# A two-point step of a Hadamard transform in place of a four-point one on TensorE, with the rest on VectorE

## What was changed

`had2` multiplies by two points of the four: each source block is multiplied with 256 columns in place of 512, blocks 0 and 1 into the first half of the bank and 2 and 3 into the second. `piece` gets two more parts (k = 4 and 5) with four more operations of 128 x 1024 that do the step left out; the result then lies in the odd quarters of `G` and in `TT`. The pieces are 11 in place of 9 for each tile, and at 4 us of planned work for each chunk they run over 24 up chunks. The turns of tiles 0 to 3, the rounding of the first down weights, two down products and the evictions between the pieces are moved to fit.

```diff
-        piece_us = (2.3, 2.3, 2.45, 2.45, 2.3, 2.3, 1.9, 1.3, 1.3)
+        piece_us = (2.3, 2.3, 2.45, 2.45, 2.45, 2.45, 2.3, 2.3, 1.9, 1.3, 1.3)
...
-            for k in range(9):
+            for k in range(11):
                 piece_plan.setdefault(34 + int(work / 4.0), []).append((t, k))
...
-            start = (40, 45, 49, 54)
+            start = (41, 47, 53, 59)
...
-            return [u - 52] if u >= 52 else []
+            if u < 56 or u >= NSTEP:
+                return []
+            return [u - 56] if u < 60 else [2 * u - 116, 2 * u - 115] \
+                if u < 64 else [u - 52]
...
-            [(0, 4), (1, 4), (0, 5), (1, 5), (0, 6), (0, 7), (1, 6), (1, 7)] + \
+            [(0, 4), (1, 4), (0, 5), (1, 5), (0, 6), (1, 6), (0, 7), (1, 7)] + \
...
                 for j in range(4):
+                    o = j // 2 * 256
                     for ts in range(2):
                         src = (hh if ts == 0 else hl)[(n0 + j) % HL]
                         mm = te.matmul(
-                            pb[b][:, :], src[:, c0:c0 + 128],
-                            hh4[:, j * 512:(j + 1) * 512],
-                            start=(j + ts == 0), stop=(j + ts == 4))
+                            pb[b][:, o:o + 256], src[:, c0:c0 + 128],
+                            hh4[:, j % 2 * 512:j % 2 * 512 + 256],
+                            start=(j % 2 + ts == 0), stop=(j % 2 + ts == 2))
...
+                def quarter(view, base, step, o):
+                    return apx(view, base + o * 256,
+                               [[step, 2], [512, 2], [1, 256]])
...
                 elif k == 4:
+                    for o, op in ((0, AX.add), (1, AX.subtract)):
+                        v_f.up(ve.tensor_tensor(
+                            quarter(g, 1024, 2048, o), quarter(TT, 0, 1024, 0),
+                            quarter(TT, 0, 1024, 1), op))
+                elif k == 5:
+                    for o, op in ((0, AX.add), (1, AX.subtract)):
+                        v_f.up(ve.tensor_tensor(
+                            quarter(TT, 0, 1024, o), quarter(g, 0, 2048, 0),
+                            quarter(g, 0, 2048, 1), op))
+                elif k == 6:
                     v_f.up(ve.tensor_reduce(tmp[:, 8:9], TT[:, :], AXL.X,
                                             AX.max, apply_absolute_value=True))
...
-            for k in range(9):
+            for k in range(11):
                 piece(4, k)
-                if k in (2, 5, 8):
-                    evict((2, 5, 8).index(k))
+                if k in (2, 6, 9):
+                    evict((2, 6, 9).index(k))
...
-            evict(11)
             wround(1, 19)
```

More of the change, by code:

```diff
@@ L1386, in piece @@
                     ve.wait_ge(a_w.sem, a_w["sgn", 1, 13])
-                if t == 4 and k == 7:
+                if t == 4 and k == 9:
                     ve.wait_ge(a_w.sem, a_w["sgn", 1, 15])
@@ L1403, in piece @@
                 elif k == 4:
+                    for o, op in ((0, AX.add), (1, AX.subtract)):
[8 more added lines that the diff above has]
+                elif k == 6:
                     v_f.up(ve.tensor_reduce(tmp[:, 8:9], TT[:, :], AXL.X,
                                             AX.max, apply_absolute_value=True))
-                elif k == 5:
-                    v_f.up(ve.tensor_reduce(tmp[:, 9:11], even, AXL.X, AX.max,
+                elif k == 7:
+                    v_f.up(ve.tensor_reduce(tmp[:, 9:11], odd, AXL.X, AX.max,
                                             apply_absolute_value=True))
-                elif k == 6:
+                elif k == 8:
                     v_f.up(ve.tensor_reduce(tmp[:, 11:12], tmp[:, 8:11],
@@ L1421, in piece @@
                                             AX.mult))
-                elif k == 7:
+                elif k == 9:
                     if t >= 1:
@@ L1425, in piece @@
                     v_f.up(ve.tensor_scalar(
-                        apx(hq16, 0, [[2048, 2], [1, 1024]]), even,
+                        apx(hq16, 1024, [[2048, 2], [1, 1024]]), odd,
                         tmp[:, 15:16], RND16, AX.mult, AX.add), ("fin", t))
@@ L1429, in piece @@
                     v_f.up(ve.tensor_scalar(
-                        apx(hq16, 1024, [[2048, 2], [1, 1024]]), tt,
+                        apx(hq16, 0, [[2048, 2], [1, 1024]]), tt,
                         tmp[:, 15:16], RND16, AX.mult, AX.add), ("q", t))
@@ L1477, in vector_prog @@
             wround(1, 15)
-            for k in range(9):
+            for k in range(11):
                 piece(4, k)
-                if k in (2, 5, 8):
-                    evict((2, 5, 8).index(k))
+                if k in (2, 6, 9):
+                    evict((2, 6, 9).index(k))
             unit(4)
-            for k in range(9):
+            for k in range(11):
                 piece(5, k)
-                if k in (1, 5, 7):
-                    evict(3 + (1, 5, 7).index(k))
+                if k in (1, 5, 9):
+                    evict(3 + (1, 5, 9).index(k))
             unit(5)
-            for k in range(9):
+            for k in range(11):
                 piece(6, k)
-                if k in (1, 5):
-                    evict(6 + (1, 5).index(k))
+                if k in (1, 4, 8):
+                    evict(6 + (1, 4, 8).index(k))
             unit(6)
-            for k in range(9):
+            for k in range(11):
                 piece(7, k)
-                if k in (1, 4, 8):
-                    evict(8 + (1, 4, 8).index(k))
+                if k in (1, 5, 9):
+                    evict(9 + (1, 5, 9).index(k))
             unit(7)
```

## The computation

```python
def hbitlinear(x, w, bits):
    xq = act_quant(fwht(x), bits)      # Walsh-Hadamard transform, 8-bit integers per token
    wq = weight_quant(w)               # ternary weights
    return jnp.einsum('bsd,fd->bsf', xq, wq)
h = hbitlinear(hidden_states, w_up, ACT_BITS)     # 2048 -> 4096
h = jnp.square(jax.nn.relu(h))
return hbitlinear(h, w_down, ACT_BITS)            # second transform: over 4096 points
```

## Where the time went without the edit

| | before |
|---|---|
| median of 2 runs | 1225.89 us (1218.96 to 1232.82) |
| profiled execution, its own time | 1214.05 us |
| its span (slowest core) | 1212.5 us |
| TensorE busy, matmuls | 1088.4 us (90%) |
| VectorE busy | 673.0 us (56%) |
| ScalarE busy | 568.6 us (47%) |
| chain that ended last | PE 53%, DMA 27%, DVE 8%, issue 6% |

### One profiled run, no edit

One profiled execution on the slowest core, in us unless ns is written; L12 is line 12 of the kernel. 1 busy time (PEld: TensorE's weight loads), 2 busy tenths in 40 slices (PEclk: granted clock), 3 DMA queues, 4 the chain that ended last, 5 costly groups with the idle time before them and its releaser, 6 DMA issues.

```text
span 1212.5 us, 16337 instructions; the slowest of 8 cores (1191.7 to 1212.5 us)
## 1 busy us (share of the span) xinstructions
PE 1088.4 (90%) x5700; PEld 616.4 (51%) x5743; DVE 673.0 (56%) x877; ACT 568.6 (47%) x733; POOL 106.6 (9%) x195
## 2 busy tenths in 40 slices
PE   4678978999898998999599999999999799989995
PEld 1224878999888533334344444444444345434442
DVE  2334334776620331587644447599965699936455
ACT  0000432444510334698888878477655402247532
POOL 0100101111110001110111111010000100011000
PEclk9898899999899987888799999999999899998998
DMA  9999999999899999696299998775146541266124
GB/s 284 334 336 338 333 337 305 304 297 315 270 323 345 332 342 342 235 316 224 61 331 339 329 338 298 281 256 196 48 142 228 209 173 36 95 242 254 36 104 174
DMA packets 46721, 305.59 MB, mean 252 GB/s; under 512 B 5448, under 2 KB 5704, under 8 KB 19912
## 3 DMA queue, kind: packets, MB, share of 16 engines
q0 software_dynamic: 27504, 191.38, 46.6%
q1 hardware_dynamic: 19138, 113.17, 27.0%
HBM read 287.43 MB, written 17.63 MB: 252 GB/s over the span
## 4 chain that ended last, share of the span: by engine, by line
PE 53%; DMA 27%; DVE 8%; issue 6%; SPq 3%; ACT 2%; another core or an unknown queue 1%; DVEq 0%; ACTq 0%; POOL 0%; POOLq 0%
PE pb L995 14%; DMA mem<-wdn 11%; PE pb L948 9%; PE pb L878 6%; PE pb L964 5%; DMA mem<-wk_t 5%; DMA mem<-wq 4%; PE pb L803 4%; PE pb L823 3%; DMA mem<-xr 3%; PE pb L710 3%; DMA mem<-wo 2%; SPq L475 2%; PE pb L644 2%; PE pb L690 2%
## 5 line engine op out<-in xcount | busy, mean ns | idle before, releaser
L948 PE MATMUL pb<-mem 128*128 128x512 bf16 x1003 | 229.3, 382 | 15.6 <-ACT mem L1780 7.7
L995 PE MATMUL pb<-mem 128*128 128x512 fp8e4 x1024 | 227.8, 385 | 14.0 <-ACT mem L1780 6.7
L1033 DVE TENSOR_REDUCE mem<-mem 128x1 f32<-128x1792 f32 x64 | 128.2, 2016 | 147.0 <-DMA mem<-xr 147.0
L995 PEld LDWEIGHTS pb<-mem 128*128 128x128 bf16 x1024 | 101.0, 99 | 139.1 <-issue 23.1
L948 PEld LDWEIGHTS pb<-mem 128*128 128x128 fp8e4 x1024 | 99.2, 98 | 137.7 <-issue 24.2
L1672 ACT ACTIVATE mem<-mem 128x2048 fp8e4<-128x2048 f32 x64 | 126.9, 1993 | 64.6 <-DVE mem L1225 57.2
L1652 ACT ACTIVATE mem<-mem 128x2048 f32<-128x2048 f32 (+1 forms) x64 | 121.8, 1904 | 40.0 <-DMA mem<-wdn 25.2
L964 PE MATMUL pb<-mem 128*128 128x512 bf16 x499 | 114.5, 379 | 0.7
L644 PE MATMUL pb<-mem 128*104 128x512 f32 x128 | 69.3, 692 | 40.6 <-DMA mem<-wq 40.6
L1225 DVE TENSOR_SCALAR mem<-mem 128x2048 f32<-128x2048 f32 x64 | 81.5, 1281 | 29.6 <-DMA mem<-wdn 29.0
L1354 DVE CAST mem<-mem 128x512 bf16<-128x512 f32 x64 | 27.9, 435 | 107.6 <-ACT mem L1783 95.6
(11 more groups left out here) (160 smaller groups left out, 1231.6 us busy)
## 6 DMA issues: line engine op xcount, KB each, us to landing
mem<-wdn POOLq DMA_DIRECT2D x61, 1024.0 KB, 7.7
mem<-wup POOLq DMA_DIRECT2D x57, 1024.0 KB, 15.6
mem<-xr POOLq DMA_DIRECT2D x64, 896.0 KB, 14.2
mem<-wq SPq DMA_DIRECT2D x16, 1024.0 KB, 41.0
mem<-wk_t SPq DMA_DIRECT2D x16, 1024.0 KB, 27.7
mem<-wv SPq DMA_DIRECT2D x16, 1024.0 KB, 17.7
mem<-wo SPq DMA_DIRECT2D x16, 1024.0 KB, 23.3
mem<-xw_t SPq DMA_DIRECT2D x13, 640.0 KB, 11.4
```

What stands on the lines that cost most here:

```text
L948: mm = te.matmul(pb[b][:, :], upr[m % 3][:, c0:c0 + 128], xq[h][:, cc * 512:(cc + 1) * 512], start=(cc == 0), stop=(cc == NCH - 1))
L995: mm = te.matmul(pb[b][:, :], hq[t][:, fc * 128:(fc + 1) * 128], dn[q % 2][fc // 16][:, c0:c0 + 512], start=(fc == 0), stop=(fc == NFCH - 1))
L1033: v_x.up(ve.tensor_reduce(xpart[:, j:j + 1], slots[k][:, 0:XRW], AXL.X, AX.add), ("x", j))
```

## Forecast, written ahead of the run

Loads of down weights bound the up phase until 733.8 us, TensorE until 784.7, then VectorE. Added 39.1 us, less 24.5 filled, less 8 saved, gives 6 to 7 us more, part possibly hidden: 1229 us, range 1211 to 1247.

## Measured

Slower: a run takes 3.5% more time than it did.

The changed kernel takes 1267.18 us (median of 11 runs, 1255.72 to 1284.11), beside 1229.17 us before (median of 10): ratio 1.0347, 95% interval 1.0298 to 1.0396. It is slower by 3.5%, some 42 us. In some executions, of either kernel, the cores of one die show a lower clock and the time is some per cent longer; all ratios and intervals here, and the times of experiments 5 and 6, leave these out, while the other medians hold all runs. Its profiled execution took 1257.28 us, with a span of 1255.7 us on core 2.

The account below looks back on a forecast made before the run.

Parts of the forecast that it names:

- Amounts: Transform matmuls on TensorE take 59 us less of some 117; 32 added half-size operations cost VectorE 39.1 us.
- 39.0 less 14.6, some 24.5 us, can be filled: VectorE's idle time in four stretches is 39.0 us; less 3.6 us of issue gaps each, 24.5 us absorb added work.
- only the stretch before the first piece can cash the short matmuls in, 8 us: From 733.8 to 784.7 us TensorE paces the chunks; halving the transform, a third of a chunk, saves 8 us.
- the saving can later be cashed only where VectorE has room: After 784.7 us VectorE is nearly full, so shorter matmuls help only where it has room; no size given.
- the later finish of tile 3, for which a load waits, can cost a few us: At the finish of tile 3, which comes later, a waiting load of down weights can cost a few us.
- all behind tile 7 moves along: After the finish of tile 7, rounding, signs, loads and last downs all shift by the 6 to 7 us added.
- The sum gives 6 to 7 us: At the end of tile 7's finish: 39.1 us added, less 24.5 filled, less 8 saved, is 6 to 7 us.
- took a part of it off: Over the whole kernel, part of the loss may hide, as the median before exceeds its profiled 1214.05 us; no size given.
- The strongest way to slower, 1257 us: VectorE's idle time from 880 to 960 us waits for down weights, unfillable: 39.1 less 8 us added; slower, chance 0.09.

Follow-up runs that it names:

- experiments 5 and 6: The changed kernel with the two-point step left out of tiles 4 to 7 (1233.62 and 1238.9 us), and out of tiles 0 to 3 (median 1248.02 us).

## Looking back

### Why the prediction was wrong

The main cause of the loss is that nearly all of the two-point step put on VectorE was added to the time: with the step left out of tiles 4 to 7 in the changed kernel, their stage got 19.1 us shorter, and left out of tiles 0 to 3, theirs got 16.6 us shorter, of 19.5 us of work each. The halved matmuls gave back nothing that the times can tell. With the matmuls halved alone the kernel stayed where it was (ratio to before 1.0003, 0.9964 to 1.0042) although TensorE's busy time fell from 1088.4 to 1031.7 us. With the long matmuls put back in the changed kernel the ratio was 1.0345, beside 1.0347 for the changed kernel itself.

- **Amounts: right.** The forecast had 59 us less of transform matmuls and 39.1 us more on VectorE. The matmuls went from 114.5 us (499 recorded) to 62.4 us (512), some 55 us less, and VectorE's busy time between its first piece and the end of tile 7 grew by 39.2 us. The Trainium skill, in TensorE: Matmul & The Clock Gate, section Back-to-back issue gap, gives N/2.4 + 2.5 ns as the gap of an isolated matmul, by which an estimate for 256 columns is 109 ns; the trace agrees, as the chain shows 16 of them in 1.75 us. The same section has some 131 ns for 512 columns in a stream of loads and matmuls; here 16 take 3.45 us, 216 ns each, and the measurement decides. That the moved step costs VectorE so much agrees with the Trainium skill, in VectorE: DVE Perf Modes, section The perf-mode tier table: an fp32 tensor_tensor runs in the slowest mode (2293 ns for 2048 elements), a tensor_scalar in a faster one (1227 ns). The traces have 2292 and 1281 ns.
- **The failed step: "39.0 less 14.6, some 24.5 us, can be filled".** It took idle time in four slices of VectorE's span as room, and so put only 6 to 7 us of the 39.1 at the end. None of it was filled on balance: between the first piece and the end of tile 7 VectorE idled 47.7 us before and 46.5 us after (core 0), and this stretch grew from 269.8 to 305.8 us (sums of the medians of the cores). The largest wait in that idle time, 18.5 us before and 18.0 after, was for ScalarE. In the up chunks in which a down weight is signed, VectorE's split waits for ScalarE's square, which stands behind a sign, which waits for VectorE's own rounding: 5.9 us a chunk with one sign, 7.8 with two, with the long matmuls and with the short ones. The plan put the added work elsewhere: the pieces of tiles 0 to 3 ran over up chunks 34 to 57 in place of 34 to 52, and the signs that began at chunk 52 were moved to 56 and later. That these gaps can't hold work is not shown, rather the reverse: in the kernel before, a chunk of 5.9 us held 2.8 us more of VectorE's work whenever the first step of the transform fell in it, and the wait was then 0.69 us in place of 3.47. A plan with pieces in these gaps was not run. When the ring was opened instead (signs one chunk later), the stage to the first down product got 13.7 us shorter, and VectorE then waited 20.6 us for down weights in place of 8.7; the time hardly moved (ratio to before 1.0306, interval 1.0227 to 1.0386, around the changed kernel's 1.0347).
- **That only the stretch before the first piece can cash the short matmuls in, 8 us: not confirmed.** From the first up matmul to the first piece it took 186.1 us before and 185.6 with the short matmuls alone; it took 189.4 us in the changed kernel with the long matmuls put back and 183.1 in the changed kernel itself. So 0.5 us show in the one pair and 6.3 in the other, and neither shows in the kernel's time.
- **That the saving can later be cashed only where VectorE has room: right.** It shows as an interaction. In the changed kernel with long matmuls, emptying the new pieces of all tiles shortened the stage of tiles 0 to 3 by only 5.5 us, as TensorE was then busy for 100.0 of its first 100 us; with short ones, emptying them for these tiles gave 16.6 us. In the kernel before, TensorE was busy for 99 of 101 us in that stage, and still the short matmuls alone didn't shorten it (103.1 us, 100.7 before): VectorE went from operation to operation without a wait, at the same pace in both. The planner had balanced two full engines: the change emptied one and filled the other.
- **That the later finish of tile 3, for which a load waits, can cost a few us: the place was right, and the plan as a whole costs more.** The new plan with all the new work left out took 1241.45 us, ratio 1.0106 (1.0037 to 1.0175). In the stages it costs 15.1 us with the long matmuls.
- **That all behind tile 7 moves along: it did, and grew by 6.4 us.** One cause, by the chain, is in the moved order of two down products: the first sign of the next weights waits for the first product of tile 7, to free its buffer. That product now comes second behind the end of tile 7. The chain of core 0, before and changed:

```profile
1041.48 8.77 PE pb L995 x32
...
1050.33 2.01 ACT mem L1672
```

```profile
1074.43 13.83 PE pb L999 x64
...
1088.34 2.01 ACT mem L1689
```

  One product (32 matmuls, 8.8 us) stood ahead of that sign, and now two do (64, 13.8 us), 5.1 us more; from the start of tile 7's last rounding to the sign it is 3.8 us more (14.9, then 18.7). This order was not run by itself; the new plan alone, which has it too, has 4.2 us of the 6.4.
- **The sum gives 6 to 7 us, some 1232 us; the forecast of 1229 us took a part of it off** because the median before lay above its profiled run (1214.05 us). No row stood behind that part.
- **The strongest way to slower, 1257 us, came nearest, and partly by luck.** It was written down as a rival with a chance of 9%: the idle time is not filled, and all 39.1 us less 8 land on the end. The first half came true, but not for the reason given. It named down weights, and of VectorE's waits in 880 to 960 us of the kernel before, 18.5 us were for ScalarE's square and 1.6 for down weights; the prediction did not read VectorE's own waits. The 8 us of gain didn't show in the time, and the price of the plan was missing, so it too fell some 10 us short.

What stays open: how the 42 us split between step and plan depends on the matmuls. With long ones it is 26.4 and 15.1 us, while with short ones the two halves of the step give back 21.0 and 16.8 us, by the stages. Short matmuls with the plan alone, and the new pieces in the old plan, weren't tried. Nor is it known what a plan with the added pieces in the gaps of the sign chunks would take.

### What to carry to other kernels

Idle time of an engine is room only if the work that would go there is free to run during the wait and the plan puts it there; list what each gap waits for, and which work stands in program order ahead of that wait, before adding anything, above all where two in-order engines hand work back and forth. Halving an engine's work in a stage where two engines are full buys nothing unless the other one is relieved as well, so never pay for it with that other one. When a gap is opened, look for the next wait behind it: here 13.7 us won in one stage were lost in the next.

### What the runs showed of the hardware

The granted TensorE clock was lower where TensorE idled more, and told nothing of the cause. On core 0 it was 1.00 in the stage with 99.25 of 101 us busy and 0.83 in that with 25.44 of 41. Over the span it was 0.902 to 0.936 on the cores of the changed kernel and 0.922 to 0.946 with the long matmuls put back, and the two are not told apart by their times. Between the cores of one execution of the kernel before, the first up matmul started anywhere between 578.5 and 597.2 us, with the same program on all. From the first piece to the end of tile 7 the same cores agreed within 2 us (271 us in all), and those of the changed kernel within 3 us. So single ends of spans scatter as much as some of the effects looked for here, and stages counted from an event in the trace scatter far less.
